# Graph attention over groups of 1024 rows: fp8 strips, one PSUM column set for high and low parts, epilogue on VectorE

**Trace summary.** One profiled execution on the slowest core, in us unless ns is written; L12 is line 12 of the kernel. 1 busy time (PEld: TensorE's weight loads), 2 busy tenths in 40 slices (PEclk: granted clock), 3 DMA queues, 4 the chain that ended last, 5 costly groups with the idle time before them and its releaser, 6 DMA issues. The chain is left out here.

```text
span 2957.3 us, 88382 instructions
## 1 busy us (share of the span) xinstructions
PE 2753.2 (93%) x32393; PEld 2115.7 (72%) x32393; DVE 2335.5 (79%) x8202; ACT 1657.9 (56%) x2638; POOL 293.6 (10%) x371
## 2 busy tenths in 40 slices
PE   5779999999999999999999998969999999999999
PEld 4778988988988988988989888844444444444444
DVE  5778999999999999999989899978655556555554
ACT  2478888988988888888889889842000001000000
POOL 1110211211211111111112110100000000000000
PEclk8689999999999999999999999989999999999999
DMA  6764454545545555545445410020000000000000
GB/s 149 140 119 88 83 97 92 87 95 95 86 91 94 88 95 95 86 92 101 81 94 97 80 38 10 9 80 1 1 1 0 0 0 1 1 29 29 0 28 14
DMA packets 72506, 182.37 MB, mean 62 GB/s; under 512 B 7584, under 2 KB 24992, under 8 KB 72096
## 3 DMA queue, kind: packets, MB, share of 16 engines
q0 software_dynamic: 36864, 134.23, 26.5%
q1 hardware_dynamic: 35232, 42.55, 4.9%
HBM read 302.45 MB, written 8.52 MB: 105 GB/s over the span
## 5 line engine op out<-in xcount | busy, mean ns | idle before, releaser
L635 ACT ACTIVATE MK<-SN,TB 128x512 fp8e5<-128x512 f32 x2336 | 1498.7, 712 | 221.3 <-PE acc L612 155.4
L612 PE MATMUL acc<-X,MK 128*128 128x132 f16 (+1 forms) x19456 | 1485.0, 213 | 0.0
L612 PEld LDWEIGHTS acc<-X,MK 128*128 128x128 fp8e5 x19456 | 1345.8, 97 | 97.9
L612 PE MATMUL acc<-X,AU 128*128 128x264 f16 x4096 | 1163.6, 284 | 35.8 <-DVE MK L705 32.9
L692 DVE TENSOR_SCALAR MK<-SN,NT 128x512 fp8e5<-128x512 f32 x1760 | 887.7, 539 | 14.5 <-DMA SN<-srow 12.4
L860 PE MATMUL sum<-ED,HS 128*128 128x512 fp8e5 x4096 | 891.9, 380 | 1.1 <-issue 0.7
L705 DVE TENSOR_TENSOR MK<-MK,AU 128x1024 uint16<-128x1024 uint16 x1024 | 723.7, 707 | 118.4 <-ACT MK L635 70.8
L1003 DVE TENSOR_SCALAR ED<-PK 128x128 uint16 (+1 forms) x4096 | 462.0, 187 | 374.4 <-PE sum L860 374.3
L860 PEld LDWEIGHTS sum<-ED,HS 128*128 128x128 f16 x4096 | 401.0, 98 | 481.1 <-issue 6.6
L612 PEld LDWEIGHTS acc<-X,AU 128*128 128x128 fp8e5 x4096 | 411.9, 101 | 47.1 <-issue 44.7
L139 PE MATMUL PKP<-PW,CA 128*128 128x8 bf16 x4096 | 306.3, 199 | 88.5 <-issue 66.2
(11 more groups left out here) (118 smaller groups left out, 749.2 us busy)
## 6 DMA issues: line engine op xcount, KB each, us to landing
CA<-in_adj POOLq DMA_DIRECT2D x256, 512.0 KB, 5.1
SN<-srow SPq DMA_DIRECT2D x64, 256.0 KB, 5.2
PK<-in_x SPq DMA_DIRECT2D x8, 512.0 KB, 10.2
XG<-in_x SPq DMA_DIRECT2D x16, 256.0 KB, 3.1
x<-XG SPq DMA_DIRECT2D x16, 256.0 KB, 3.8
H1T<-x SPq DMA_DIRECT2D x8, 512.0 KB, 6.8
XL<-x SPq DMA_DIRECT2D x16, 256.0 KB, 3.2
out<-XL SPq DMA_DIRECT2D x16, 256.0 KB, 3.2
```

Source lines behind the costliest of these rows:

```text
L612: mm = pe.matmul(acc[bank][:, col:col + width], lhs, rhs, start=(n == 0 and bank not in touched), stop=(n == NB - 1), skip_group_check=True)
L635: c = act.activation(MK[:, n % SLOTS, h, :], SN[:, kp, h, :], ACT.Relu, bias=TB[:, n, h:h + 1], scale=BIG, saturate=False)
```

**Starting point.**

| | us |
|---|---|
| median of 3 runs | 2956.19 (2945.26 to 2958.87) |
| span of the profiled execution | 2957.3 |
| TensorE matmul busy | 2753.2 (93%) |
| TensorE weight loads busy | 2115.7 (72%) |
| VectorE busy | 2335.5 (79%) |
| ScalarE busy | 1657.9 (56%) |
| GpSimd busy | 293.6 (10%) |

**Task.**

```python
h = jnp.maximum(_layernorm(x), 0.0)
# attention, 4 heads of 32 features
h = jnp.einsum('ni,hid->hnd', h, W)
energy = leaky_relu(s_src[:, :, None] + s_dst[:, None, :], negative_slope=0.2)
energy = jnp.where(adj[None] > 0, energy, NEG_INF)
x = x + reshape(einsum('hij,hjd->hid', softmax(energy, -1), h), (N, 128))
h = jnp.maximum(_layernorm(x), 0.0)
# two graph layers
layer = lambda h, ws, wn: relu(h @ ws.T + (A @ h) @ wn.T)
x = x + layer(layer(h, ...), ...)
```

**Patch.**

- A group has 1024 rows instead of 512, so there are 8 groups; compares work on 1024 columns and the mask on 4 x 512 words. ScalarE takes 2.4 heads in the mean instead of 2.29, VectorE 1.6 instead of 1.71.
- High and low parts go into the same PSUM columns. Each product is two matmuls with the same weights, one after the other: 66 columns each for a head, 132 each for the edges (for one block of eight, four of 66). X is no longer scaled by 2048 for its low part.
- The epilogue has 11 operations on 8 blocks of rows, all on VectorE. Seven PSUM banks are copied out for each 1024 rows; before it was seven for each 512.
- The strips of `adj` are cast to fp8 instead of bf16 and packed by the same matmuls. GpSimd's load loop is unrolled.

```diff
-    return 3 if n % 7 in (1, 4) else 2
+    return 3 if n % 5 in (1, 3) else 2
...
 def pieces(k):
+    s = 6 * k
+    if s % SLOTS_A_BANK == SLOTS_A_BANK - 1:
+        edges = [(None, s, 1), (None, s + 1, 1)]
+    else:
+        edges = [(None, s, 2)]
+    return edges + [(h, s + 2 + h, 1) for h in range(HEADS)]
...
-        self.CA = ctx.enter_context(nc.sbuf_tensor("CA", [P, STRIPS, SW], BF16))
+        self.CA = ctx.enter_context(nc.sbuf_tensor("CA", [P, STRIPS, SW], F8))
...
-        MK = sb("MK", [P, SLOTS, HEADS, 512], F8)
-        SN = sb("SN", [P, 2, HEADS, 512], F32)
+        MK = sb("MK", [P, SLOTS, HEADS, GW], F8)
+        SN = sb("SN", [P, HEADS, GW], F32)
...
-            for T in range(8, 13):
+            for T in range(PLANES, N // P):
                 packing.load_tile(pool, T)
-            with nc.gpsimd.Fori(1, PACKED_GROUPS - 1) as g:
-                during(g, 4)
...
+            def product(g, n, k, h, s, width, first):
+                bank, col = s // SLOTS_A_BANK, s % SLOTS_A_BANK * SLOTW
+                out = acc[bank][:, col:col + width * SLOTW]
+                if h is None:
+                    lhs = AU[:, n // CHUNK % 2, n % CHUNK, k, :].bitcast(F8)
+                    heads = slice(0, HEADS) if width == 2 else slice(2 * (s - 6 * k), 2 * (s - 6 * k) + 2)
+                    rhs = [X[:, n, part, heads, HC:2 * HC] for part in range(2)]
+                else:
+                    lhs = MK[:, n % SLOTS, h, k * P:(k + 1) * P]
+                    rhs = [X[:, n, part, h, :] for part in range(2)]
+                pe.matmul(out, lhs, rhs[0], start=first, stop=False, skip_group_check=True)
+                return pe.matmul(out, lhs, rhs[1], start=False, stop=(n == NB - 1), skip_group_check=True)
...
-            with nc.tensor.Fori(0, PACKED_GROUPS) as g:
+            with nc.tensor.Fori(0, OCT - 1) as g:
                 group(g, True)
-            with nc.tensor.Fori(PACKED_GROUPS, GROUPS) as g:
-                group(g, False)
+            group(OCT - 1, False)
...
-                dve.tensor_tensor(m, m, edges.unsqueeze(1).broadcast_to([P, HEADS, 4 * QW]), ALU.bitwise_and) \
+                dve.tensor_tensor(m, m, edges.unsqueeze(1).broadcast_to([P, HEADS, GW // 2]), ALU.bitwise_and) \
                    .then_inc(masks_ready, 1)
...
+                if i == 0:
+                    op = dve.tensor_tensor(under, edges, under, ALU.subtract)
+                elif i == 1:
+                    both = heads.rearrange("p k h (c x) -> p k (h c) x", c=2)
+                    ab = AB[:, ds(g * PLANES, PLANES), :]
+                    op = dve.tensor_tensor(both, both, ab.unsqueeze(3).broadcast_to([P, PLANES, 2 * HEADS, HC]), ALU.mult)
+                elif i == 2:
+                    op = dve.tensor_tensor(over, over, under, ALU.add)
```

More of the change, by code:

```diff
@@ L63 @@
 CHUNK = 8
[L64 to L76, removed]
-def act_heads(n):
-    return 3 if n % 7 in (1, 4) else 2
[L85 to L89, removed]
-def pieces(k):
[L94 to L101, removed]
+GW = PLANES * P
+SLOTW = 2 * HC
+SLOTS_A_BANK = 7
+BANKW = SLOTS_A_BANK * SLOTW
+ACC_BANKS = 7
+PACK_AT = {7 * m + step: (m, (2 * step, 2 * step + 1)) for m in range(PLANES) for step in range(4)}
+KEEP_AT = {7 * m + 7: m for m in range(PLANES)}
+EP = 11
+EP_AT = {3: 0, 6: 1, 10: 2, 13: 3, 14: 4, 15: 5, 16: 6, 18: 7, 22: 8, 26: 9, 30: 10}
+def act_heads(n):
+    return 3 if n % 5 in (1, 3) else 2
+def pieces(k):
+    s = 6 * k
[4 more added lines that the diff above has]
+    return edges + [(h, s + 2 + h, 1) for h in range(HEADS)]
 class Packing:
@@ L317, in _ @@
             pool.memset(EPSC[:], EPS).then_inc(w_mem, 1)
-            with nc.gpsimd.Fori(0, 5) as T:
+            for T in range(5):
                 packing.load_tile(pool, T)
@@ L321, in _ @@
             pool.partition_all_reduce(GM[:], MX[:], P, RMAX).then_inc(all_max, 1)
-            with nc.gpsimd.Fori(5, 8) as T:
+            for T in range(5, 8):
                 packing.load_tile(pool, T)
@@ L448, in attention_stage @@
         sem = lambda n: ctx.enter_context(nc.semaphore(n))
-        AU = sb("AU", [P, 2, CHUNK, 4, QW], U16)
-        MK = sb("MK", [P, SLOTS, HEADS, 512], F8)
-        SN = sb("SN", [P, 2, HEADS, 512], F32)
[L452 to L458, removed]
+        AU = sb("AU", [P, 2, CHUNK, PLANES, QW], U16)
+        MK = sb("MK", [P, SLOTS, HEADS, GW], F8)
+        SN = sb("SN", [P, HEADS, GW], F32)
+        EV = sb("EV", [P, PLANES, HEADS + 2, SLOTW], F32)
+        XG = sb("XG", [P, HEADS, PLANES, HD], F32)
+        SM = sb("SM", [P, 2, PLANES, HEADS], F32)
+        acc = [ctx.enter_context(nc.psum_tensor(f"acc{i}", [P, 512], F32)) for i in range(ACC_BANKS)]
+        EVf = EV[:].rearrange("p k s x -> p (k s x)")
         waited = sem("waited")
-        ep_waited = sem("ep_waited")
-        s_in = [sem("s_in0"), sem("s_in1")]
+        s_in = [sem(f"s_in{h}") for h in range(HEADS)]
         unpacked = sem("unpacked")
@@ L473, in attention_stage @@
         block = ctx.enter_context(nc.Block())
[L475 to L525, removed]
@@ L527, in _, with bank_width, load_s, load_s_after @@
+        x_u, x1_u = (v.rearrange("(h u p k) d -> u p h (k d)", h=HEADS, u=OCT, k=2) for v in (x, x1_dram))
+        def bank_width(b):
+            return min(BANKW, PLANES * 6 * SLOTW - b * BANKW)
         @block.sync
         def _(sp):
-            def load_s(g, slot):
+            def load_s(g, h):
+                sp.dma_start(SN[:, h, :], srow_dram[h:h + 1, ds(g * GW, GW)].broadcast_to([P, GW])).then_inc(s_in[h], 16)
+            def load_s_after(g):
                 for h in range(HEADS):
-                    sp.dma_start(SN[:, slot, h, :], srow_dram[h:h + 1, ds(g * 512, 512)].broadcast_to([P, 512])) \
-                      .then_inc(s_in[slot], 16)
@@ L548, in swap_x @@
-            def swap_x(u, kp):
-                store_x1(u, kp)
-                sp.wait_ge(x1_out, u * 32 + (kp * 16 + 16))
-                load_x(*((u, 1) if kp == 0 else (u + 1, 0)))
-            load_s(0, 0)
-            load_s(1, 1)
-            load_x(0, 0)
-            with nc.sync.Fori(0, OCT - 1) as u:
-                load_s_after(u * 2, 0)
-                swap_x(u, 0)
-                load_s_after(u * 2 + 1, 1)
-                swap_x(u, 1)
-            swap_x(OCT - 1, 0)
-            store_x1(OCT - 1, 1)
@@ L564, in _, with load_x, store_x1 @@
-            sp.wait_ge(x1_out, 16 * GROUPS)
+                    if h < 3:
+                        sp.wait_ge(gt_act, g * NB + NB)
+                    if h > 1:
+                        sp.wait_ge(gt_dve, g * NB + NB)
+                    load_s(g + 1, h)
+            def load_x(u):
+                sp.dma_start(XG[:].rearrange("p h k x -> p h (k x)"), x_u[u]).then_inc(xg_in, 16)
+            def store_x1(u):
+                sp.wait_ge(ep, u * EP + EP + 1)
+                sp.dma_start(x1_u[u], XG[:].rearrange("p h k x -> p h (k x)")).then_inc(x1_out, 16)
@@ L566, in _ @@
+            for h in range(HEADS):
+                load_s(0, h)
+            load_x(0)
+            load_s_after(0)
+            with nc.sync.Fori(1, OCT - 1) as g:
+                store_x1(g - 1)
+                sp.wait_ge(x1_out, g * 16)
+                load_x(g)
+                load_s_after(g)
+            store_x1(OCT - 2)
+            sp.wait_ge(x1_out, 16 * OCT - 16)
+            load_x(OCT - 1)
+            store_x1(OCT - 1)
+            sp.wait_ge(x1_out, 16 * OCT)
         @block.gpsimd
@@ L567, in _ @@
         def _(pool):
-            def during(g, tiles):
-                for j in range(4 * STRIPS):
-                    if j // STRIPS < tiles:
-                        packing.load_strip(pool, g * 4 + (9 + j // STRIPS), j % STRIPS)
-                    if j in EP_POOL_AT:
-                        epilogue(pool, g - 1, EP_POOL_AT[j])
-            for T in range(8, 13):
-                packing.load_tile(pool, T)
-            with nc.gpsimd.Fori(1, PACKED_GROUPS - 1) as g:
-                during(g, 4)
@@ L581, in _ @@
-            during(PACKED_GROUPS - 1, 3)
-            for g in (PACKED_GROUPS, PACKED_GROUPS + 1):
-                for i in EP_POOL_AT.values():
-                    epilogue(pool, g - 1, i)
+            for T in range(PLANES, N // P):
+                packing.load_tile(pool, T)
         @block.tensor
         def _(pe):
+            def product(g, n, k, h, s, width, first):
[10 more added lines that the diff above has]
+                return pe.matmul(out, lhs, rhs[1], start=False, stop=(n == NB - 1), skip_group_check=True)
@@ L590, in group @@
                     if packs and n in PACK_AT:
-                        m, o = PACK_AT[n]
-                        packing.pack(pe, g * 4 + (8 + m), o)
+                        m, units = PACK_AT[n]
+                        for o in units:
+                            packing.pack(pe, g * 8 + (8 + m), o)
                     pe.wait_ge(masks_ready, g * NB + (n + 1))
                     pe.sem_inc(waited, 1)
```

(215 more changed lines are left out.)

44 lines of the change are left out of this document (14 added, 30 removed).

**After the run.** The kernel now needs 3.2% less time.

The changed kernel takes 2862.99 us (median of 4 runs, 2861.78 to 2869.8) against 2957.53 us; the ratio is 0.9684, with a 95% interval of 0.9659 to 0.971. That is 3.2% faster, about 94 us.

A forecast was written before the change was run, and what follows sets the result against it. TensorE was taken to bound the attention, VectorE close behind. Extra matmuls +40 us, group heads -45, last groups some -10 and packing -50 (half of 95) made about -65 us: 2890 us, range 2800 to 3030.

The forecast's parts named there:

- more matmuls: Attention, TensorE: a block streams the same 792 columns in about ten matmuls instead of six, about +40 us over 512 steps.
- fewer group heads: Attention, starts of groups: eight group heads of 5 to 6 us each go, -45 us.
- quicker last rows: Last groups, without packing and bound by VectorE: they gain some 10 us.
- quicker packing: Packing matmuls: fp8 halves the weights' stride in bytes; 57 to 30 ns would save about 95 us, 50 counted.
- TensorE sets the pace: Attention: TensorE bounds the time, VectorE close behind; after the change 1024 rows take TensorE 3.34 us against 3.26.
- a 66-column matmul costs half a 132-column one: Products on TensorE: a 66-column matmul takes about 29 ns, with its weight load hidden.
- The strongest way to a slower kernel: Weight loads or shared-column accumulations hold 66-column runs at 35 ns: +209 us, near 3100 us; slower had 0.22.
- Its 2.5 ns for an extra matmul: Product blocks on TensorE: at most 2.5 ns per extra matmul, estimated from a block exceeding its columns by 0.02 us.
- VectorE stays under TensorE: Attention: VectorE needs 3.45 us summed against 3.57 before, even if compares only double; overlap brings both under TensorE.
- the longer epilogue against fewer PSUM copies: VectorE's epilogue: its greater length is paid by half as many PSUM copies.

**Why the prediction was right, and which steps of it were not.**

The prediction said 2890 us (2800 to 3030), faster with 0.66; 2863 us was measured, 94 us less than before. It forecast that TensorE would stay the engine that sets the pace, with one cost (more matmuls) and three gains (fewer group heads, quicker last rows, quicker packing). In what follows, TensorE's stops are what the intervals between its matmuls in the attention have over the median of their class, from 200 ns on.

**The main cause.** Packing is quicker. Fp8 strips bring the 128 weights of a packing matmul from 16 to 8 bytes apart, and 4096 such matmuls start every 33 instead of every 60 ns. With the weights put back to 16 bytes apart, the changed kernel took 2955 us: 92 us more, and as much as before the change. The full worth of this comes out only where VectorE has slack. In groups of 512 rows, 8 bytes alone gave 43 us, as VectorE then held TensorE up (with its compares halved as well the kernel took 2838 us); with the epilogue taken off GpSimd, whose operations had made VectorE's compares and masks some 125 us longer, it was 110 us, without groups of 1024 and without shared PSUM columns. In the changed kernel two things relieve VectorE: its compares and masks no longer run beside GpSimd's epilogue, and the longer operations do the same work in less time (their durations add up to 1237 us, against 1546 us in groups of 512 with the whole epilogue on VectorE). Which of the two was needed there was not separated; the changed kernel with GpSimd's share of the epilogue was not run. The runs around it:

| kernel | us |
|---|---|
| groups of 512, 16 bytes, shared epilogue (before) | 2957 |
| groups of 512, 16 bytes, VectorE's compares halved | 2940 |
| groups of 512, 8 bytes (bf16), shared epilogue | 2915 |
| groups of 512, 8 bytes (fp8), shared epilogue, GpSimd's load loop unrolled | 2938 |
| groups of 512, 8 bytes (bf16), VectorE's compares halved | 2838 |
| groups of 512, 8 bytes (bf16), whole epilogue on VectorE | 2847 |
| groups of 1024, 16 bytes (fp8), whole epilogue on VectorE | 2955 |
| groups of 1024, 8 bytes (fp8), whole epilogue on VectorE (after) | 2863 |

**TensorE sets the pace, a 66-column matmul costs half a 132-column one: right.** Long runs of 66 columns start every 29 to 30 ns, though two after one another add to the same PSUM columns. A block takes 0.36 us as forecast. The strongest way to a slower kernel, 35 ns in such runs, did not come. The price of the extra matmuls was put at 40 us over the attention. By the medians of their intervals it is 13 us; what single intervals have over the median below 200 ns, outside of the stretches at 1.2 GHz, grew by another 31 us, from 5 to 36 us. That makes 44 us, near the forecast. Its 2.5 ns for an extra matmul were not what its own row gives: 0.02 us over the five or six matmuls of a block are 3 to 4 ns each. TensorE: Matmul & The Clock Gate in the Trainium skill, section "Wait — 56ns, not 53.3ns?", gives N / 2.4 GHz + 2.5 ns from start to start, which is an estimate of 30 ns for 66 columns and 57.5 ns for 132. The traces have 29 to 30 ns for 66 columns, and for 132 columns 57 ns with the masked comparisons before the change and 60 ns with the edges after it.

**Packing: the mechanism was right, the term was sized at half.** The prediction saw that fp8 halves the stride in bytes, put the gain at 95 us if 57 ns fell to 30, and counted 50 of it, since it left open whether the interval would fall and whether VectorE would bind first. The intervals fell from 60 to 33 ns, and the attention got back 97 us. With bf16 and 8 bytes the interval was 33 ns too, with fp8 and 16 bytes 60 ns: the distance in bytes sets it, and the type has no part in it. SBUF — State Buffer in the Trainium skill, section "Specifications (TRN2)", says that an SBUF line has 16 bytes and full bandwidth wants at least two accesses to each line. These runs agree: two weights in a line at 8 bytes, one at 16, and 33 against 60 ns. The input stage was not in the sum. It ended at 153.4 to 155.5 us in the five kernels with 8 bytes and at 166.3 to 167.9 us in the three with 16: another 12 us or so.

**VectorE stays under TensorE: the outcome right, the reason wrong.** The prediction doubled the mean of 549 ns to 1.10 us for a compare of 1024 columns, and measured was 0.748 us. The mean was a mixture: 480 ns when VectorE was alone, up to 2526 ns beside GpSimd. The true step is 267 ns for 512 more columns. The prediction set the longer epilogue against fewer PSUM copies. That came out: VectorE's copies and epilogue operations last 104 us in sum before and 105 us after. But it had no term for what GpSimd's share cost: 140 us of epilogue on GpSimd made VectorE's compares and masks 125 us longer, while in groups of 512 the same seven operations on VectorE lengthen its epilogue by 81 us. SBUF — State Buffer in the Trainium skill, section "Who interferes with whom", has GpSimd and VectorE share one pair of ports; a VectorE instruction in one of its two-port modes or with two inputs in SBUF contends for it, and whoever comes first holds it for its whole instruction. The 79 of 87 compares that end 0.28 to 0.30 us behind GpSimd's operation fit that; no run here shows the ports themselves, or in which mode the compares ran.

**Half as many group heads, 45 us: right in itself, but new stops took it back.** The stops where TensorE's loop over the groups turns were 13 of 5.3 us each, 68 us, and are 6 of 4.1 us, 25 us: 44 us less (the prediction took eight heads of 5 to 6 us away; seven of 5.3 us went). Those at the starts of steps fell by another 31 us, from 36 to 4 us. Yet all stops together fell by 21 us only, from 104 to 83 us, since a new kind came, which the prediction had no term for: 51 stops within a step, of 0.3 to 3.6 us and 50 us in all, and four more between packing matmuls, 4 us, with no wait of the profile behind them. The kernel before has none. Here is one of them, in the timeline of TensorE after the change:

```profile
1012.74 0.22 PE L504 MATMUL acc<-X,AU 128*128 128x132 f16 x1
1015.06 0.20 PE L503 MATMUL acc<-X,MK 128*128 128x66 f16 x1 [2.10 <-issue]
```

An instruction transfer was under way at that point (from 1012.4 us, 1.4 us long). The 51 stops fall on 11 of the 5760 places in the stream of matmuls of a group; three of these places have a stop in all seven turns of the loop, and from one place to the next it is a whole number of times 125 to 127 matmuls. A group brings 46 to 49 instruction packets of 16 KiB on one queue, one for each 118 to 125 matmuls. So the stops belong to places in the instructions and not to the data. The last group, whose code stands outside of the loop and which packs nothing, has none of them. But only 11 of the 51 have an instruction transfer that ended in them. That TensorE runs short of instructions there is argued, not shown, and why some places stop it and others don't is open.

**The last rows, without packing: gain 10 us, measured 22.** They took 208.8 us in two groups and take 187.0 us in one; VectorE was busy 96.9 of 100 us there before, from 1850 us on.

**Larger groups and shared columns: no net gain of their own found.** With 8 bytes and the epilogue on VectorE, groups of 512 took 2847 us and the changed kernel 2863 us. The two also differ in the strips' type and in GpSimd's unrolled loop. That pair of differences alone, in the kernel before at 8 bytes, made 2938 of 2915 us, with 89 instead of 69 us of stops where the loop turns. So the 16 us can't be put on the groups as they are; in the traces, the changed kernel's matmuls of the products take 13 us more by their medians, the small excesses over the medians 9 us more, and its stops 9 us less. Left open: why fp8 strips with the unrolled loop were slower there by 23 us, and how the changed kernel would do with bf16 strips, which was not run.

**What to carry to other kernels.**

Look at the bytes between neighbouring weights of a short matmul: here matmuls of 8 columns started every 33 ns with weights 8 bytes apart and every 60 ns with 16, and an index that brought them nearer did the same for the interval as a smaller type (the words held other columns by it, so the order would have to be made up for elsewhere). Before a mean duration is scaled, look at its minimum, median and maximum: a long tail can be another engine in the way, and here it was GpSimd's epilogue, which ran at VectorE's cost. When two engines are both busy for over 90% of a stage, as here, the relief of one may show its worth only with the other relieved as well (43 us alone, 119 us with VectorE's compares halved), so test such parts together and apart.

**What the runs showed of the hardware that was not expected.**

- Packing matmuls of 8 columns start every 60 ns with weights 16 bytes apart and every 33 ns with 8 bytes, in bf16 and in fp8 alike; the load itself lasts 162 to 168 or 117 to 118 ns.
- A float compare to fp8 on VectorE took 480 ns for 512 and 747 ns for 1024 columns, and up to 2526 ns beside a float operation of GpSimd; 79 of 87 such compares ended 0.28 to 0.30 us behind GpSimd's operation.
- Pairs of 66-column matmuls that add to the same PSUM columns run at 29 to 30 ns each, with a weight load of 97 to 98 ns before each hidden.
- With 29 ns from matmul to matmul, TensorE stopped for 0.3 to 3.6 us at 11 fixed places of a loop of 5760 matmuls, 51 times and 50 us in all; the last group, outside of the loop and without packing, had no such stop.
